# Depthwise convolution of an attention kernel: the first image's chunks transposed once and spread by a read from DRAM, the second image's repeated on ScalarE and weighed on VectorE

## The diff under test

First image: ScalarE normalises the chunk once (128 x 128). TensorE transposes it once, a 128 x 128 copy takes it to SBUF, a transfer writes it to DRAM, and a second transfer reads it back with each row read for four partitions in turn, so that the point is now innermost on the partitions. GpSimd multiplies the 128 x 512 result by the point weights, which are laid out along the partitions. Chunks are turned 7 ahead of their matmuls and read back 5 ahead.

Second image (`DIRECT`): ScalarE normalises the chunk, a second ScalarE operation repeats it four times into 128 x 512, four transposes turn it, and VectorE multiplies by the point weights while it takes it out of PSUM. It is turned one chunk ahead. Fifteen chunks in place of twenty are woven into the attention, and those left are laid otherwise around the projection and the norm.

```diff
@@ -47,10 +47,18 @@
 CENTRED_ON_ACT = 4
 CHUNKS = CT * IMG // CHUNK_ROWS
 CHUNKS_CT = IMG // CHUNK_ROWS
-Z_RING = 3
-Z_ON_ACT = ((0, 0, 1), (0, 0, 0))
+Z_RING = 4
+SPREAD_RING = 6
 ZW_RING = 4
-POOL_POINTS = 2
+DIRECT = (0, 1, 2, 3, 4, 5, 6, 7, 8, 9, 10, 11, 12, 13, 14, 15, 16, 17, 18, 19, 20, 21, 22, 23)
+DIRECT_AHEAD = 1
+COPIES = 3
+TURN_AHEAD = 7
+IN_AHEAD = 5
...
+WEIGH_AHEAD = 1
...
     return next(w for w, window in enumerate(WINDOWS) if row in window[2])
 
 
+def direct(b, c):
+
+    return b == BATCHES - 1 and c in DIRECT
+
+
...
-        return group_norm(b, 1) + [("norm_weights", b)]
-
-    def weigh_first(b):
-        return [("weigh", b, c) for c in range(ZW_RING)]
+        return group_norm(b, 1)
...
 
     def turned(b, c):
-        return [("turn", b, c), ("turn_out", b, c)]
+        if direct(b, c):
+            return [("repeat", b, c), ("turn", b, c), ("weigh_out", b, c)]
+        return [("turn", b, c), ("turn_out", b, c), ("z_out", b, c)]
...
-    def conv(b, c):
-
-        jobs = []
-        if c == 0:
-            jobs += turned(b, 0) + turned(b, 1)
-        if c + 4 < CHUNKS:
-            jobs += [("weigh", b, c + 4)]
-        jobs += ended(b, c - 1)
-        if c + 2 < CHUNKS:
-            jobs += turned(b, c + 2)
+    def conv(b, c, images):
+
+        n = CHUNKS * b + c
+        jobs = ended(b, c - 1)
+        last = turns_until(n, images)
+        for at in upto("turn", last, images):
+            jobs += [("scale",) + to for to in upto("scale", turn_place(*at) + 1, images)]
+            jobs += turned(*at)
+        jobs += [("z_in",) + at for at in upto("z_in", n + IN_AHEAD, images) if not direct(*at)]
+        jobs += [("weigh",) + at for at in upto("weigh", n + WEIGH_AHEAD, images) if not direct(*at)]
         jobs += [("conv", b, c)]
...
     start = CONV_FROM
-    spread(start - 5, start, weigh_first(0))
-    spread(start, LAST, [job for c in range(CONV_BESIDE) for job in conv(0, c)])
+    place(start - 10, ("load_w",))
+    each = (LAST - start) / CONV_BESIDE
+    for n in range(CHUNKS):
+        at = start + min(n, CONV_BESIDE) * each + max(n - CONV_BESIDE, 0) * LATE_EACH
+        for name, lead in zip(("scale", "turn", "z_in", "weigh"), LEADS):
+            if at - lead < LAST + (TURN_LATE if name != "weigh" else 0):
+                for to in upto(name, n, 1):
+                    place(at - lead, *(turned(*to) if name == "turn" else [(name,) + to]))
+        if n < CONV_BESIDE:
+            place(at, *ended(0, n - 1), ("conv", 0, n))
...
     order += woven()
 
     order.append(("load_y", 1))
-    for c in range(CONV_BESIDE, CONV_LAST):
-        order += conv(0, c)
-    for i in range(CT * QC):
+    order += conv_to(CONV_FIRST, 1)
+    for i in range(CT):
         order += project(1, i)
-    for c in range(CONV_LAST, CONV_NORM):
-        order += conv(0, c)
-    order += norm_y(1) + weigh_first(1)
-    for c in range(CONV_NORM, CHUNKS):
-        order += conv(0, c)
-    for c in range(CHUNKS):
-        order += conv(1, c)
+    order += conv_to(CONV_LAST, 1)
+    for i in range(CT, CT * QC):
+        order += project(1, i)
+    order += conv_to(CONV_NORM, 1)
+    first, rest = norm_y(1)[:2], norm_y(1)[2:]
+    order += first + conv_to(CONV_NORM + 1, 1) + rest + conv_to(CONV_NORM + 2, 1) + conv_to(CHUNKS * BATCHES, 2)
     return order, placed
...
-ACT_COST = {"qk_hi": .5, "v_out": .4, "copy_acc": .5, "copy_den": .5, "weigh": 1, "norm_x": .5, "xn_hi": .5,
+PE_COST = {"qk": .7, "v": .55, "proj": .72, "pv": .98, "den": .98, "turn": .15, "conv": 1.36, "max_rows": .2, "gn": .2}
+ACT_COST = {"qk_hi": .5, "v_out": .4, "copy_acc": .5, "copy_den": .5, "scale": .25, "norm_x": .5, "xn_hi": .5,
-DVE_COST = {"qk_lo": .6, "proj_out": .7, "stats": .6, "turn_out": .6, "outputs": .6, "invert": .25}
+DVE_COST = {"qk_lo": .6, "proj_out": .7, "stats": .6, "turn_out": .25, "weigh_out": .65, "outputs": .6, "invert": .25}
...
-CONV_FROM = 82.5
-CONV_BESIDE = 20
-CONV_LAST = 21
-CONV_NORM = 22
+CONV_FROM = 85.5
+CONV_BESIDE = 15
+LEADS = (4.7, 3.7, 2.2, 1.7)
+CONV_LAST = 16
+CONV_FIRST = 18
+TURN_LATE = 0
+LATE_EACH = 0.55
+CONV_NORM = 19
...
-        z = stage[:].rearrange("q a n -> q (a n)")[:, 0:Z_RING * ACROSS * P].rearrange(
-            "q (r h c) -> q r h c", r=Z_RING, c=P).bitcast(F32)
+        z = [stage[:].rearrange("q a n -> q (a n)").bitcast(F32)[:, QN * n:QN * n + QN].rearrange("q (h c) -> q h c", c=P) for n in range(Z_RING)]
+        later = zw[:].rearrange("c r h y p x -> c (r h y p x)")
+        scaled = [later[:, P * n:P * n + P] for n in range(SCALED_RING)]
+        turned_z = [later[:, P * n:P * n + P] for n in range(SCALED_RING, SCALED_RING + TURNED_RING)]
+        copies = [spread_home[:, C + QN * n:C + QN * n + QN] for n in range(SPREAD_RING, SPREAD_RING + COPIES)]
+        spread_z = [spread_home[:, QN * n:QN * n + QN] for n in range(SPREAD_RING)]
+        convw_s = spread_home[:, QN * SPREAD_RING:QN * SPREAD_RING + C].rearrange("q (t c) -> q t c", t=CT)
+        z_rows = nc.dram_tensor("z_rows", (BATCHES * CHUNKS, P // POINTS, QN), F32, kind="Internal").ap()
...
+            def z_out(b, c):
+
+                sp.wait_ge(turned_ready[z_on_act(b, c)], z_count(b, c))
+                n = moved_count(b, c) % TURNED_RING
+                sp.dma_start(z_rows[CHUNKS * b + c].rearrange("q (h c) -> (q h) c", c=P), turned_z[n]).then_inc(z_written[n], 16)
+
+            def z_in(b, c):
+
+                n = moved_count(b, c)
+                sp.wait_ge(z_written[n % TURNED_RING], 16 * (n // TURNED_RING + 1))
+                if n >= SPREAD_RING:
+                    sp.wait_ge(z_weighed, n - SPREAD_RING + 1)
+                sp.dma_start(spread_z[n % SPREAD_RING],
+                             z_rows[CHUNKS * b + c].unsqueeze(1).to_broadcast([P // POINTS, POINTS, QN])).then_inc(z_landed[n % SPREAD_RING], 16)
+
...
                 ps = bank_of(pe, ("turn", b, c))
-                pe.wait_ge(pool_weighed, (b * CHUNKS + c + 1) * POOL_POINTS)
-                pe.wait_ge(act_weighed, (b * CHUNKS + c + 1) * (POINTS - POOL_POINTS))
-                blocks = zw[:, c % ZW_RING].rearrange("c h y p x -> c h (y p x)")
-                for at in range(ACROSS):
-                    mm = pe.transpose(ps[:, at * P:(at + 1) * P], blocks[:, at], ident_s[:])
+                n = turn_place(b, c)
+                rows = scaled[n % SCALED_RING]
+                if direct(b, c):
+                    pe.wait_ge(copies_ready, direct_count(b, c) + 1)
+                    for h in range(ACROSS):
+                        mm = pe.transpose(ps[:, h * P:(h + 1) * P], copies[direct_count(b, c) % COPIES][:, h * P:(h + 1) * P], ident_s[:])
+                else:
+                    pe.wait_ge(scaled_ready, n + 1)
+                    mm = pe.transpose(ps[:, 0:P], rows, ident_s[:])
                 mm.then_inc(turned, 1)
...
-                pe.wait_ge(z_ready[z_on_act(b, c)], z_count(b, c))
+                if direct(b, c):
+                    pe.wait_ge(z_direct, direct_count(b, c) + 1)
+                else:
+                    pe.wait_ge(z_weighed, moved_count(b, c) + 1)
...
-                    mm = pe.matmul(part, z[:, slot, h, :], tent[:, ys_in, xs_in], start=(first and h == 0),
+                    mm = pe.matmul(part, z[slot][:, h], tent[:, ys_in, xs_in], start=(first and h == 0),
-                if last:
-                    mm.then_inc(conv_full, 1)
+                mm.then_inc(conv_full, 1)
...
-            def weigh(b, c):
-                wait_weigh(act, b, c)
-                for p in range(POOL_POINTS, POINTS):
-                    rows, zw_p, scale, shift_p = weighed(b, c, p)
-                    act.activation(zw_p, rows, ACT.Identity, bias=shift_p, scale=scale).then_inc(act_weighed, 1)
+            def scale_chunk(b, c):
+
+                n = turn_place(b, c)
+                if n % CHUNKS == 0:
+                    act.wait_ge(gn_step[1], GN_LINKS[1] * (b + 1))
+                if n == 0:
+
+                    for j in range(HG):
+                        act.wait_ge(packed[j], PACKED * ALL)
+                if n >= SCALED_RING:
+                    act.wait_ge(turned, n - SCALED_RING + 1)
+                form = "c (h y x) -> c h y x" if direct(b, c) else "c (y x h) -> c h y x"
+                act.activation(scaled[n % SCALED_RING].rearrange(form, h=ACROSS, x=BLOCK_X), chunk_rows(b, c), ACT.Identity,
+                               bias=shift[1][:, 0:1], scale=rstd[1][:, 0:1]).then_inc(scaled_ready, 1)
+
+            def repeat_chunk(b, c):
+
+                n = direct_count(b, c)
+                act.wait_ge(scaled_ready, turn_place(b, c) + 1)
+                if n == 0:
+                    act.wait_ge(convw_loaded, 16)
+                if n >= COPIES:
+                    act.wait_ge(turned, turn_place(BATCHES - 1, DIRECT[n - COPIES]) + 1)
+                rows = scaled[turn_place(b, c) % SCALED_RING].rearrange("c (h q) -> c h q", h=ACROSS)
```

(120 more changed lines are left out.)

59 lines of the change are left out of this document (27 added, 32 removed).

## The computation

```python
def reference(x, qkv_w, proj_w, proj_b, weight_coord, radius, weights):   # x: 16 x 384 x 32 x 32, float32
    # layer 0: 12 heads of 32 over the 1024 pixels of an image
    qkv = einsum('bnc,oc->bno', tokens(_gn(x)), qkv_w)
    attn = softmax(einsum('bhnd,bhmd->bhnm', q, k) * 32 ** -0.5)
    x = x + image(einsum('bnc,oc->bno', einsum('bhnm,bhmd->bhnd', attn, v), proj_w) + proj_b)
    # layer 1: depthwise 11 x 11 convolution; the kernel of channel c is a sum of 4 tents
    d = relu(1.0 - abs(weight_coord - kernel_coord).sum(axis=2) / radius)      # 4 points x 121
    kernels = flip(transpose(matmul(weights, d)))                              # weights: 384 x 4
    return x + conv_general_dilated(_gn(x), kernels, padding=5, feature_group_count=384)
    # _gn: each image and each of 32 groups of channels to mean 0 and variance 1
```

## The kernel as it stood

| | |
|---|---|
| time, median of 3 runs | 534.2 us (533.54 to 534.99) |
| time of the profiled execution | 533.33 us |
| span of its slowest core | 531.5 us (cores: 528.3 to 531.5) |
| TensorE (PE) busy | 513.4 us, 97% |
| GpSimd (POOL) busy | 395.1 us, 74% |
| VectorE (DVE) busy | 374.4 us, 70% |
| ScalarE (ACT) busy | 310.4 us, 58% |
| chain that ended last | PE 76%, DVE 9%, DMA 6%, SP queue 4%, ACT 2%, issue 2%, POOL 1% |

### One profiled run, no edit

The page is one execution under the profiler, slowest core; times in us unless marked ns, Lnnn a source line. Parts: engine busy times, 40 slices in busy tenths (PEclk is TensorE's granted clock), DMA queues, the critical chain, the costliest instruction groups (busy, mean ns, idle before and its releaser), DMA issues.

```text
span 531.5 us, 8478 instructions; the slowest of 8 cores (528.3 to 531.5 us)
## 1 busy us (share of the span) xinstructions
PE 513.4 (97%) x2878; PEld 345.9 (65%) x2878; DVE 374.4 (70%) x631; ACT 310.4 (58%) x603; POOL 395.1 (74%) x310
## 2 busy tenths in 40 slices
PE   5979999999999999999999999999999999998997
PEld 5868655644565456677665666544467776787997
DVE  3689996676766777656587668777765678674654
ACT  2811665678665665667656645566877687406450
POOL 5510499989999789999997996799997454317560
PEclk9999999999999999999999999999999999998999
DMA  7381381015500253006070005410000101301111
GB/s 221 89 196 41 121 193 46 2 60 123 135 6 9 74 120 81 1 2 190 23 167 22 1 22 120 108 35 1 22 3 21 41 2 60 120 0 41 41 41 40
DMA packets 21027, 35.08 MB, mean 66 GB/s; under 512 B 7224, under 2 KB 9720, under 8 KB 20984
## 3 DMA queue, kind: packets, MB, share of 16 engines
q1 hardware_dynamic: 20840, 34.15, 24.4%
q10 hardware_dynamic: 144, 0.39, 0.4%
HBM read 12.23 MB, written 3.24 MB: 29 GB/s over the span
## 4 chain that ended last, share of the span: by engine, by line
PE 76%; DVE 9%; DMA 6%; SPq 4%; ACT 2%; issue 2%; POOL 1%; ACTq 0%; DVEq 0%; POOLq 0%
PE acc_o L1058 14%; PE side L1118 9%; PE side L1043 8%; PE side L1022 8%; DVE halfmax L1539 7%; PE side L1010 6%; PE score_t L1043 5%; PE score_t L1022 4%; PE acc_d L1070 4%; SPq L940 3%; PE side L1153 3%; PE score_t L1098 2%; DMA qp<-maxrow 2%; PE score_t L1153 2%; PE side L1098 2%
## 5 line engine op out<-in xcount | busy, mean ns | idle before, releaser
L1539 DVE TENSOR_REDUCE halfmax<-side 128x1 f32<-128x512 f32 x236 | 155.5, 682 | 57.7 <-PE side L1022 57.0
L807 POOL TENSOR_TENSOR probsum<-probsum,probs 128x1024 f32<-128x1024 f32 x72 | 170.4, 2433 | 0.0
L1283 ACT ACTIVATE probs<-side 128x512 f32<-128x512 f32 x232 | 132.0, 601 | 56.4 <-PE side L1043 54.5
L807 POOL TENSOR_TENSOR probsum<-probs 128x1024 f32<-128x1024 f32 x48 | 114.0, 2406 | 51.5 <-ACT probs L1283 51.5
L1022 PE MATMUL side<-kp,qp 96*128 96x512 f32 x236 | 96.1, 418 | 2.5 <-DMA qp<-stage 1.9
L1043 PE MATMUL side<-qp,kp 97*128 97x512 f32 x232 | 93.4, 410 | 0.8 <-DMA qp<-maxrow 0.4
L1539 DVE TENSOR_REDUCE halfmax<-score_t 128x1 f32<-128x512 f32 x121 | 80.8, 681 | 17.2 <-PE score_t L1022 17.1
L1058 PE MATMUL acc_o<-probs,v 128*32 128x512 f32 x768 | 92.3, 598 | 0.0
L1283 ACT ACTIVATE probs<-score_t 128x512 f32<-128x512 f32 x121 | 72.2, 601 | 33.4 <-PE score_t L1043 32.0
L1022 PEld LDWEIGHTS side<-kp,qp 96*128 96x128 f32 x236 | 44.4, 189 | 36.6 <-issue 19.6
L1118 PE MATMUL side<-tent,stage 128*128 128x182 f32 (+5 forms) x288 | 55.5, 337 | 0.0
(11 more groups left out here) (187 smaller groups left out, 784.0 us busy)
## 6 DMA issues: line engine op xcount, KB each, us to landing
qp<-stage SPq DMA_DIRECT2D x72, 128.0 KB, 2.4
kp<-zw SPq DMA_DIRECT2D x69, 128.0 KB, 2.4
rden<-den_rows SPq DMA_DIRECT2D x11, 256.0 KB
attn<-in_x SPq DMA_DIRECT2D x4, 512.0 KB, 4.5
y_first<-in_x SPq DMA_DIRECT2D x6, 256.0 KB, 5.9
y_first<-in_x SPq DMA_DIRECT2D x3, 512.0 KB, 6.8
out_y<-y_first SPq DMA_DIRECT2D x3, 512.0 KB, 2.7
v<-in_x SPq DMA_DIRECT2D x3, 512.0 KB, 5.6
```

What stands on the lines that cost most here:

```text
L807: e.tensor_tensor(total, before, probs[:, u % PROB_RING, heads, :], ALU.add).then_inc(done, 1)
L1283: act.activation(probs[:, u % PROB_RING, j, :], side[BANK["scores", u, j]][:], ACT.Exp, scale=SCALE).then_inc(exp_done, 1)
L1539: dve.tensor_reduce(halfmax[:, half, col, keys:keys + 1], side[BANK["smax", a, k]][:], AX.X, ALU.max).then_inc(smax_read, 1)
```

## Forecast, written ahead of the run

The prediction took TensorE, busy 97% of the span, to bound the kernel wherever the change acts. Its terms: 534.2 - 7.9 (transposes) - 2.5 (norm and clock) + 1 (new waits) = 524.8 us, range 520 to 530.5.

## Timing with the edit

Faster: a run takes 0.86% less time than it did.

The kernel takes 530.22 us (median of six executions), against 534.32 us before: 4.1 us less. One of the six took 578.9 us, with the cores of one die at a lower granted clock; the median of the other five is 529.82 us, 4.5 us less than before, and they give the ratio of 0.9914 (95% interval 0.9891 to 0.9937). The forecast was 524.8 us with a range of 520 to 530.5: the direction was right, and the gain was less than half of the 9.4 us forecast.

What follows compares the result with a forecast made beforehand.

Steps and rivals of the forecast that it cites:

- 24 chunks x 0.33 us = 7.9 us off TensorE: First image: TensorE loses three of four transposes on each of 24 chunks, saving 7.9 us.
- 1 us for the less even weave and the GpSimd product: Cost term: 1 us added for waits that the less even weave and GpSimd's product for the first image bring.
- 2 us back at the group norm: Around the group norm: nine chunks left after the attention in place of four cover it better, saving 2 us.
- 0.5 us of the clock: In the 10 us after 485 us, granted clock 0.83 costs up to 1.7 us; 0.5 us of it counted as gain.
- The second image's route: Per chunk: four transposes kept, ScalarE 0.48 us normalising plus 0.6 repeat, fitting under 1.94; VectorE's product about 0.68 us.
- The trip through DRAM: First image's chunks: the trip is long but should be hidden, as chunks are turned 7 ahead.
- The way named to the other side: SyncE's queue or GpSimd's landing wait stalls the weave 1 us in about ten steps: 537 us; chance of slower 0.08.

## Looking back

### Why the prediction was right in its direction and more than twice too high

**The main cause of the gain is the 72 transposes that TensorE no longer makes for the first image.** With these transposes alone put back in the changed kernel, the stretch from the first score tile to the last matmul (median of 8 cores) went from 463.4 to 468.4 us, against 468.8 to 469.3 us in two profiles of the kernel before. Over the cores that kept the full granted clock throughout, the span went from 522.4 to 527.5 us, against 528.1 us before. All the rest of the change together is worth 0.4 to 0.9 us.

**"24 chunks x 0.33 us = 7.9 us off TensorE": right as work, not fully paid out as time.** TensorE's slots for transposes (from the start of a record to the next, without waiting) fell from 19.8 to 12.2 us, 7.6 us. But putting them back, 7.4 us of slots, cost 5.0 us, as TensorE then waited 1.6 us less. The step took it that an engine at 97% busy passes every microsecond on. TensorE never waited in the weave of attention and convolution before, because its own work hid VectorE and GpSimd; with that work gone it waits for them.

**"1 us for the less even weave and the GpSimd product": this is the term that failed, with the next.** In its place 2.8 us of new waits came: 1.1 us in the weave, and 1.7 us at the end of the attention, where they grew from 0.3 to 2.0 us. With GpSimd's product of the weights cut to a quarter of its width and all else kept, the stretch from the first score tile on took 460.2 us in place of 463.4 and the kernel 525.7 us in place of 530.2: the product's other three quarters cost 3.2 us. The forecast compared the new product (about 1.3 us alone, which is right: 1.27) with GpSimd's two jobs of before, which took 0.45 us each, by GpSimd's own time. What it did not ask is whom the product slows. It reads two operands from SBUF, and so do VectorE's sums of probabilities; side by side both take longer. Four sums that took 5.2 us beside narrow products took 8.1 us beside full ones, and all twenty went from 26.8 us a core before to 30.0. The additions of convolution windows, for which TensorE waits, stand behind them in VectorE's order. The Trainium skill, page "SBUF — State Buffer", section "Who interferes with whom", says that a VectorE instruction with two SBUF inputs contends with a GpSimd instruction that reads SBUF. The traces agree: VectorE's sums take 1.22 us with no GpSimd work beside them and 1.87 us, mean of 32, with GpSimd at work on two-operand instructions for over nine tenths of their length. How much of the 3.2 us comes by VectorE, and how much by the product's own length, no run separates; 0.84 us of it is a wait on the product itself, behind the group norm.

**"2 us back at the group norm": 0.5 came.** Around the norm TensorE waited 1.95 us before and 1.4 us after the change, on the median core. The count of chunks left to fill the gap was right, nine in place of four, but not their order on GpSimd: it works in order, stood idle for 8.2 us on the norm, and only then made the last three products, at 1.24 us each, while TensorE waited 0.84 us for one of them. With the products ordered three chunks ahead that wait was gone, the last stage fell from 77.2 to 76.1 us and the kernel took 527.8 us.

**"0.5 us of the clock" after the norm: read from one core.** In the profile of before the late stretch at the lower clock was on one core of eight, where that stage took 73.8 us in place of 72.1; it was on two of eight when before was run again. On the median core there was nothing to win.

**The second image's route: right.** ScalarE's repeat took 0.60 us as estimated, VectorE's product 0.68, and TensorE still makes a chunk in 1.94 us.

**The trip through DRAM "should be hidden": right on half of the cores.** The reads land 3.6 us after their issue in the median, but 7.0 us at most. On four of eight cores one read landed so late that GpSimd's product and with it TensorE's convolution waited, 0.35 to 1.32 us, most on the slowest core. The way named to the other side was a weave stalled by SyncE's queue, or by GpSimd's wait for a landing, by 1 us in each of about ten steps; it came at one step, not ten. (It was priced at 13 us, which its own ten steps of 1 us do not give.)

**The sum that the runs give.** On the median core, from the first score tile on: 7.6 us of transposes off, 0.5 us less waiting at the norm and 0.6 us less in the attention before the last maxima tile, 2.8 us of new waits. That is 5.9 us (469.3 to 463.4 us), where the forecast had 9.4 (7.9 + 2.5 - 1). The measured gain, 4.1 to 4.5 us, is less than that for two reasons. The first is the clock at the start. It lies at 1.2 in place of 2.4 GHz for stretches whose number differs from core to core and from execution to execution; a core's span grows by 1.1 to 1.4 us with each. The changed kernel had 2.1 a core, the kernel before 1.5 to 1.7 in 28 executions, so its mean core gained 5.2 us and not 5.7 or more. The second is that the slowest core decides. The changed kernel's cores lie 6.5 us apart on average and those of before 4.4 us, and a part of that is TensorE's waits in the weave: in the profile they differ from 0.3 to 1.6 us among the cores, and before there were none. The change is not shown to cause more stretches at the lower clock: a copy of it with two constants of the start put back had 1.3 a core and took 528.0 us, but copies with the new ones had 1.3, 1.6 and 2.1. Whether it has a small share in them is open. The Trainium skill, page "TensorE: Matmul & The Clock Gate", section "What's actually happening", says of the start of a kernel that how many matmuls run at the lower clock varies from run to run of the same kernel; here the stretches do, from 0 to 4 a core in one kernel.

### What to carry to other kernels

Work taken off an engine that is busy 97% pays in full only as long as the engines that it hid keep up: ask which of them comes next, and what the change adds to it. When an operation with two SBUF operands moves to GpSimd, price it also by VectorE's two-operand work beside it, and look at what stands behind that work in VectorE's order. Judge whether a transfer is hidden by its latest landing on every core, not by the median one: one late read of 7.0 us cost the slowest core 1.3 us. To close a gap with work that is ready, see that all engines which prepare it have it ahead of the wait in their own order, not TensorE alone.

### What the runs showed of the hardware

- VectorE's 128 x 1024 float32 sum from SBUF takes 1.22 us alone and up to 2.35 us beside GpSimd's two-operand work; GpSimd's 128 x 512 product takes 1.27 us alone and up to 2.33. Four sums and four GpSimd operations that would take 10.0 us one after the other (4 x 1.22 + 4 x 1.27) were all done between 427.07 and 436.26 us, in 9.2 us: side by side they gained almost nothing.
- Before, with one-operand 128 x 128 operations and tiny 128 x 1 ones on GpSimd in that place, it was mostly GpSimd that paid: 24 sums with GpSimd at work throughout took 1.22 us, as alone, while 56 of GpSimd's 128 x 128 operations that ran in part beside a sum took 0.87 us on average in place of 0.45.
- Cores that run the same program on the same chip differ by 5.2 to 7.6 us in span in five executions of the changed kernel. In its profile 4.5 of 6.7 us come before the first score tile, at 56.4 us on one core and at 61.0 us on another.
